# Projecting the last attention's first sequences among the last down steps of the FFN, without a barrier between the two

### What is the reference?

```python
x = layernorm(x + sparse_attention(x))          # 32 heads, top-128 mask
x = layernorm(x + ffn(x))                       # weights unpacked from 4 bits
x = layernorm(x + gqa(x))                       # 32 query heads, 8 key heads of 16
x = layernorm(x + dora(x))                      # (W + B A) / column norm * magnitude

def ffn(x):                                     # 512 -> 1376 -> 512
    gate, up = x @ Wg, x @ Wu
    return (gate * sigmoid(gate) * up @ Wd).astype(float16)

def gqa(x):
    q, k, v = x @ Wq.T, x @ Wk.T, x @ Wv.T
    return softmax(q @ k.T / 4) @ v @ Wo.T + bo
```

### What was edited?

The barrier `ffn_done` is gone. After the last products TensorE transposes two normalised tiles, does the next to last down step, projects K, V and half of Q of the first sequence, does the last down step, and goes on with the projections. ScalarE and VectorE follow the same order, and the last four layer norms lie behind the first sequence's parts. On-chip buffers are laid out anew, so that the projections write over buffers that are dead by then; the weights of Q go over the packed FFN weights and are loaded when Wf is scaled. The spare rows of ks are filled over 4 partitions instead of 32, qs is no longer zeroed there, and the transposed scores contract over 100 rows instead of 128.

Within the FFN, the first step of the later quarters does its down step ahead of its products, the LoRA product and the scaling of Wf are spread over several steps and use bank 3 alone, and additions and statistics of a layer norm lie in steps of their own.

```diff
     def products(s, kind):
...
-                if s == ADAPT + 1 and kind == 0:
-                    pe.wait_ge(sem("effW"), k + 1)
-                if s == ADAPT + 9 and kind == 0 and k == 0:
-                    pe.wait_ge(sem("Wf"), 1)
+                if k == KT - 1 and kind == 0 and ADAPT < s <= ADAPT + KT:
+                    pe.wait_ge(sem("effW"), s - ADAPT)
+                if k == KT - 1 and kind == 0 and s == ADAPT + 9:
+                    pe.wait_ge(sem("colnorm"), 1)
...
     # tensor_ffn, quarter q, step m
+                if q and m == 0:
+                    tensor_down(s - 2, 0)
+                    tensor_down(s - 2, 1)
                 products(s, 0)
-                if s >= 2:
-                    down(s - 2, 0)
+                if s >= 2 and m:
+                    tensor_down(s - 2, 0)
                 products(s, 1)
-                if s >= 2:
-                    down(s - 2, 1)
-                if s == ADAPT:
-                    for k in range(KT):
-                        lora_product(k)
+                if s >= 2 and (m or not q):
+                    tensor_down(s - 2, 1)
+                if ADAPT <= s < ADAPT + KT:
+                    lora_product(s - ADAPT)
...
-        for s in (4 * FM - 2, 4 * FM - 1):
-            down(s, 0)
-            down(s, 1)
-        ffn_done(pe)
...
     # tensor_gqa
-        for step in range(16):
-            sequence_work(0, step, starting=True)
-        for step in range(8):
-            sequence_work(1, step, starting=True)
+        x2_transpose(0)
+        tensor_down(LAST - 1, 0)
+        x2_transpose(1)
+        tensor_down(LAST - 1, 1)
+        for step in range(6, 10):
+            sequence_work(0, step, starting=True)
+        tensor_down(LAST, 0)
+        tensor_down(LAST, 1)
+        for step in range(10, 16):
+            sequence_work(0, step, starting=True)
+        for step in range(10):
+            sequence_work(1, step, starting=True)
         for i in range(AHEAD):
             row_maxima(i)
-            if i < 8:
+            if 2 <= i < 8:
                 sequence_work(1, 8 + i, starting=True)
...
     # scalar_gqa
-        for step in range(16):
+        for step in range(6):
+            sequence_work(0, step, starting=True)
+        inter_hi(LAST)
+        for step in range(6, 14):
+            sequence_work(0, step, starting=True)
+        for t in range(NT - 4, NT):
+            y_half(t)
+        for step in range(14, 16):
             sequence_work(0, step, starting=True)
...
     # vector_ffn
+        def norm_take():
+            dve.wait_ge(sem("adapt_ps"), 2)
+            dve.tensor_copy(colnorm[:], PS[:, YB + KT - 1, :]).then_inc(sem("colnorm"), 1)
+
+        def norm_scale(k):
+            dve.tensor_tensor(Wf[:, k, :], Wf[:, k, :], colnorm[:], ALU.mult).then_inc(sem("Wf"), 1)
...
-                if q and 2 <= m <= 5:
-                    norm(4 * q - 6 + m)
+                if q and 2 <= m <= 9 and m % 2 == 0:
+                    norm_add(4 * q - 5 + m // 2)
+                elif q and 2 <= m <= 9:
+                    vector_layer_stats(1, 4 * q - 5 + m // 2, "ffn")
...
     # vector_gqa
         dve.wait_ge(sem("gqa_tables"), 32)
-        for i in range(2):
-            dve.tensor_copy(ks[i][96:P], kones_f[96:P]...)
-            dve.tensor_scalar(qs[i][96:P]..., 0.0, None, ALU.mult)
         for step in range(16):
             sequence_work(0, step, starting=True)
-        for step in range(8):
+        for t in range(NT - 4, NT):
+            norm_add(t)
+            vector_layer_stats(1, t, "ffn")
+            if t < NT - 2:
+                spare_rows(t - NT + 4)
+            if t == NT - 3:
+                for step in range(8):
+                    sequence_work(1, step, starting=True)
+        for step in range(8, 10):
             sequence_work(1, step, starting=True)
...
     # sync_gqa
-        sync.dma_start(wqkv[:], rows_of(a["wqkv"])).then_inc(sem("wqkv"), 16)
+        sync.wait_ge(sem("Wf"), KT)
+        sync.dma_start(wq, rows_of(a["wqkv"])[:, :, 0:D]).then_inc(sem("wqkv"), 16)
+        sync.dma_start(wkv[:], rows_of(a["wqkv"])[:, :, D:D + 2 * P]).then_inc(sem("wqkv"), 16)
         sync.dma_start(hpar[:], a["hpar"]).then_inc(sem("gqa_tables"), 16)
-        sync.dma_start(kones_f[96:P], a["kones"]).then_inc(sem("gqa_tables"), 16)
+        products_done(sync)
+        sync.dma_start(kones_f[96:100], a["kones"]).then_inc(sem("gqa_tables"), 16)
```

More of the change, by code:

```diff
@@ L184, in build_in @@
     cdiag = wtmp[:].rearrange("p (k n) -> p k n", k=KT)
+    colnorm = sb(ffn, "colnorm", [P, D])
+    nib = sb(ffn, "nib", [P, 512], U16)
+    ints = sb(ffn, "ints", [P, 2, FM, KT, P], F32R)
+    mag = sb(ffn, "mag", [P, KT])
+    ccol = sb(ffn, "ccol", [P, KT])
+    gs16 = sb(ffn, "gs16", [P, 2, FM, KT], F16)
+    gs = sb(ffn, "gs", [P, 2, FM, KT])
     Wdh = sb(ffn, "Wdh", [P, FM, D], F32R)
     Wdl = sb(ffn, "Wdl", [P, FM, D], F32R)
-    nib = sb(ffn, "nib", [P, 512], U16)
     x1h = sb(ffn, "x1h", [P, KT, QUARTER], F32R)
@@ L201, in build_in @@
     gqa = ExitStack()
+    wq = packed[:, 0:KT * D].rearrange("p (k n) -> p k n", k=KT)
+    wkv = sb(gqa, "wkv", [P, KT, 2 * P])
+    x2T = sb(gqa, "x2T", [P, KT, S])
+    khi = sb(gqa, "khi", [P, 2, S], F32R)
+    klo = sb(gqa, "klo", [P, 2, S], F32R)
     hpar = sb(gqa, "hpar", [P, 2])
-    x2T = sb(gqa, "x2T", [P, KT, S])
-    wqkv = sb(gqa, "wqkv", [P, KT, D + 2 * P])
+    mT = sb(gqa, "mT", [KVH * G, P])
     qhi = sb(gqa, "qhi", [P, G, S], F32R)
     qlo = sb(gqa, "qlo", [P, G, S], F32R)
-    khi = sb(gqa, "khi", [P, 2, S], F32R)
-    klo = sb(gqa, "klo", [P, 2, S], F32R)
     khr = sb(gqa, "khr", [P, S], F32R)
     klr = sb(gqa, "klr", [P, S])
-    qs = [sb(gqa, f"qs{i}", [P, KVH // 2, G, S], F32R) for i in range(2)]
-    ks = [sb(gqa, f"ks{i}", [P, KVH // 2, 2, S], F32R) for i in range(2)]
     v32 = [sb(gqa, f"v32{i}", [P, 2, KVH, 32]) for i in range(3)]
+    qs, ks = [], []
+    for i in range(2):
+        qs.append(sb(gqa, f"qs{i}", [P, KVH // 2, G, S], F32R))
+        ks.append(sb(gqa, f"ks{i}", [P, KVH // 2, 2, S], F32R))
+        if i == 0:
+            kones_f = sb(gqa, "kones_f", [P, 2, S])
     gmax = [sb(gqa, f"gmax{i}", [P, 2, KVH // 2, G]) for i in range(2)]
-    kones_f = sb(gqa, "kones_f", [P, 2, S])
-    mT = sb(gqa, "mT", [KVH * G, P])
     mhi = [sb(gqa, f"mhi{i}", [KVH * G, P], F32R) for i in range(2)]
@@ L232, in build_in @@
     TB2, PJ, GS, GT, GY, OUT = 0, 1, 2, 4, 6, 7
+    ALT = (GS, GT)
+    LAST = 4 * FM - 1
     ORDER = (0, 2, 1, 3)
@@ L260, in attention_done, with products_done @@
         eng.wait_ge(sem("prob"), N)
[L262 to L265, removed]
+    def products_done(eng):
+        eng.wait_ge(sem("y"), 8 * (LAST + 1))
     def tensor_index():
@@ L472, in tensor_attention, with tensor_down @@
         attention_done(pe)
+    def tensor_down(s, half):
+        q, m = divmod(s, FM)
+        M = P if m < FM - 1 else FLAST
+        if half == 0:
+            pe.wait_ge(sem("inter_lo"), s + 1)
+            if q == 0:
+                pe.wait_ge(sem("weight_lo"), m + 1)
+        for i in (2 * half, 2 * half + 1):
+            cols = slice(i * P, (i + 1) * P)
+            if m == 0 and q >= 1:
+                pe.wait_ge(sem("y16"), 4 * (q - 1) + i + 1)
+            bank = PS[:, DB + i, :]
+            pe.matmul(bank, inth[s % HELD][0:M, cols], Wdh[0:M, m, :], start=(m == 0), stop=False)
+            pe.matmul(bank, inth[s % HELD][0:M, cols], Wdl[0:M, m, :], start=False, stop=False)
+            ins = pe.matmul(bank, intl[s % HELD][0:M, cols], Wdh[0:M, m, :], start=False, stop=(m == FM - 1))
+            if m == FM - 1:
+                ins.then_inc(sem("down"), 1)
+            elif half == 1 and i == 3:
+                ins.then_inc(sem("down_part"), 1)
     def tensor_ffn():
@@ L496, in products @@
                     pe.wait_ge(sem("y_dve"), 2 * v - 3 + k)
-                if s == ADAPT + 1 and kind == 0:
-                    pe.wait_ge(sem("effW"), k + 1)
-                if s == ADAPT + 7 and kind == 0 and k == 0:
+                if k == KT - 1 and kind == 0 and ADAPT < s <= ADAPT + KT:
+                    pe.wait_ge(sem("effW"), s - ADAPT)
+                if k == KT - 1 and kind == 0 and s == ADAPT + 7:
                     pe.wait_ge(sem("ccol"), 1)
-                if s == ADAPT + 9 and kind == 0 and k == 0:
-                    pe.wait_ge(sem("Wf"), 1)
+                if k == KT - 1 and kind == 0 and s == ADAPT + 9:
+                    pe.wait_ge(sem("colnorm"), 1)
                 pe.matmul(PS[:, YB + k, :], ints[:, kind, m, k, :], x1h[:, k, :], start=True, stop=False)
@@ L505, in products @@
                           stop=True).then_inc(sem("y"), 1)
[L507 to L525, removed]
         def lora_product(k):
[L528 to L531, removed]
+            pe.wait_ge(sem("y_dve"), 4 * (ADAPT + k) + 4)
             if k == 0:
                 pe.wait_ge(sem("lora"), 64)
```

(85 more changed lines are left out.)

27 lines of the change are left out of this document (8 added, 19 removed).

### Where does the old version spend its time?

The page is one execution under the profiler, slowest core; times in us unless marked ns, Lnnn a source line. Parts: engine busy times, 40 slices in busy tenths (PEclk is TensorE's granted clock), DMA queues, the critical chain, the costliest instruction groups (busy, mean ns, idle before and its releaser), DMA issues.

```text
span 1960.0 us, 28410 instructions
## 1 busy us (share of the span) xinstructions
PE 1807.4 (92%) x9920; PEld 1348.2 (69%) x9920; DVE 1318.8 (67%) x3749; ACT 928.7 (47%) x2384; POOL 484.6 (25%) x435
## 2 busy tenths in 40 slices
PE   8989877999999999999997889999958999999986
PEld 7878766787878787888885566777745555555442
DVE  2887877666666666666687988687846656565642
ACT  2222324556656666666564655455413444434431
POOL 0000002333333333343343322020120212221222
PEclk9999989999999999999998999899978999999988
DMA  5000012101010101010000430000022222112200
GB/s 193 13 22 12 12 39 92 44 1 44 1 44 1 44 1 44 1 63 1 1 1 24 110 107 1 1 1 1 1 72 60 56 60 52 33 45 60 56 13 16
DMA packets 47569, 70.65 MB, mean 36 GB/s; under 512 B 7681, under 2 KB 28194, under 8 KB 47428
## 3 DMA queue, kind: packets, MB, share of 16 engines
q1 hardware_dynamic: 47428, 68.84, 12.2%
HBM read 45.19 MB, written 4.23 MB: 25 GB/s over the span
## 4 chain that ended last, share of the span: by engine, by line
PE 63%; DVE 14%; issue 3%; ACT 3%; POOL 1%; DMA 1%; SPq 0%; DVEq 0%; POOLq 0%; ACTq 0%
PE PS L422 4%; PE PS L411 4%; PE PS L692 3%; PE PS L399 3%; PE PS L713 3%; PE PS L617 3%; PE PS L722 3%; PE PS L437 3%; PE PS L681 3%; PE PS L439 3%; PE PS L438 3%; PE PS L660 3%; PE PS L383 2%; PE PS L503 2%; PE PS L504 2%
## 5 line engine op out<-in xcount | busy, mean ns | idle before, releaser
L1583 POOL TENSOR_TENSOR prob<-prob,rsum 128x512 f32<-128x512 f32 (+1 forms) x128 | 190.5, 1488 | 413.5 <-DVE rsum L1253 413.5
L869 ACT ACTIVATE prob<-prob,nmax 128x128 f32<-128x128 f32 (+1 forms) x512 | 225.2, 444 | 0.2 <-DVE nmax L1247 0.2
L1475 DVE TENSOR_REDUCE gmax<-PS 128x2 f32<-128x512 f32 x256 | 164.5, 683 | 75.7 <-PE PS L660 75.7
L1557 POOL TENSOR_TENSOR rstd<-stat,minus_half 128x1 f32<-128x1 f32 x64 | 36.1, 564 | 652.8 <-DVE stat L1130 652.8
L1034 ACT ACTIVATE gp<-PS 128x512 f32<-128x512 f32 x256 | 138.7, 595 | 122.4 <-PE PS L681 122.1
L1247 DVE CUSTOM_DVE_ANT_0 prob<-PS,mask 128x128 f32<-128x128 f32 (+1 forms) x512 | 151.9, 353 | 46.3 <-PE PS L397 44.5
L503 PE MATMUL PS<-x1h,ints 128*128 128x512 f32 x352 | 152.2, 432 | 26.7 <-DVE x1l L1316 9.8
L855 ACT ACTIVATE qtok<-PS 128x256 f32<-128x256 f32 x128 | 49.4, 386 | 206.3 <-DVE r L1225 206.3
L504 PE MATMUL PS<-x1l,ints 128*128 128x512 f32 x352 | 143.4, 407 | 0.0
L876 ACT ACTIVATE pT<-PS 128x512 f32<-128x512 f32 (+1 forms) x128 | 104.0, 813 | 75.5 <-PE PS L411 73.8
L287 PE MATMUL PS<-XT,wq_i 128*128 128x128 f32 x1024 | 120.8, 278 | 0.0
(11 more groups left out here) (195 smaller groups left out, 4488.8 us busy)
## 6 DMA issues: line engine op xcount, KB each, us to landing
wt_o<-in_o_w SPq DMA_DIRECT2D x8, 1024.0 KB, 8.3
qs<-qhi SPq DMA_DIRECT2D x64, 128.0 KB, 2.4
packed<-in_qpack SPq DMA_DIRECT2D x33, 128.0 KB, 2.1
packed<-zeros SPq DMA_DIRECT2D x33, 128.0 KB, 3.0
XT<-in_xT SPq DMA_DIRECT2D x8, 512.0 KB, 3.6
wq_i<-in_wq_i SPq DMA_DIRECT2D x4, 1024.0 KB, 10.9
wt_qn<-in_qnT SPq DMA_DIRECT2D x8, 512.0 KB, 3.7
X<-in_x SPq DMA_DIRECT2D x4, 1024.0 KB, 9.5
```

The source lines that it names most:

```text
L869: ins = act.activation(p, p, ACT.Exp, bias=nmax[i % 3][:, h:h + 1], scale=-1.0, accum_out=psum_[i % 3][:, h:h + 1])
L1475: dve.tensor_reduce(gmax[t % 2][:, :, p2, g], PS[:, GS + a_, :].rearrange("p (h n) -> p h n", h=2), AX.X, ALU.max, negate=True).then_inc(s ...
L1583: pool.tensor_tensor(p, p, rsum[i % 3][:].unsqueeze(2).broadcast_to([P, HC, nk]), ALU.mult).then_inc(sem("prob"), 1)
```

### How fast was the old version?

| | |
|---|---|
| median of 3 runs | 1957.17 us (1953.29 to 1958.75) |
| the profiled execution, its span | 1961.35 us, 1960.0 us |
| TensorE (PE) busy, over the span | 1807.4 us, 92% |
| VectorE (DVE) busy | 1318.8 us, 67% |
| ScalarE (ACT) busy | 928.7 us, 47% |
| GpSimd (POOL) busy | 484.6 us, 25% |
| PE busy, 1330 to 1415 us (last FFN quarter, 85 us) | 81.61 us, granted clock 0.98 |
| PE busy, 1425 to 1445 us (20 us) | 3.34 us, granted clock 0.91, then 0.50 |

### Faster or slower?

Run time went down by 1.7%.

| | before | after |
|---|---|---|
| median (runs, lowest to highest) | 1956.39 us (4, 1953.29 to 1958.75) | 1922.62 us (4, 1919.85 to 1923.45) |
| ratio, 95% interval | | 0.9826, 0.9808 to 0.9843 |
| span of the profiled execution | 1960.0 us | 1922.1 us |

What follows compares the result with a forecast made beforehand. The prediction took a chain of short waits on every engine to bound the handover, with TensorE over 90% busy through the FFN before it. Sum: 1957.2 less 32 (handover) less 8 (FFN) gives 1917 us, range 1902 to 1934.

Steps and rivals of the forecast that it cites:

- The mechanism of the handover: Last FFN product to first transposed score: without the barrier, first-sequence projections go among the last down steps, avoiding norms and loads.
- the 32 forecast: Handover from the last gate/up product to the first transposed score: 47 us for 79, a gain of 32 us.
- the term for TensorE's work up to the last Q part: Handover: two transposes, two down steps, K, V and four Q projections in about 14.5 us, plus 1.5 us of drain.
- The term of the row maxima: Handover, on VectorE before the first transposed score: eight row maxima take about 14 us.
- The other terms: Handover: VectorE's four additions with statistics, two fills and second sequence's parts, about 12.5 us; the maxima's copy, 4.2 us.
- The estimate by the copies: Handover: first Q copy starts at about 1432 us instead of 1462.4, and the 31 us behind it end at 1463.
- the FFN's gain: Inside the FFN: of 9.5 us of TensorE's waits for x1l and Wf, 8 us counted as gained.
- The down step at the quarter starts: Inside the FFN: a down step fills most of the wait for x1l, about 7 of 9.8 us.
- The wait for Wf: Inside the FFN: TensorE's wait of 2.5 us for the scaled weights of the fourth layer goes.
- The slower case: Mixed fixed order holds TensorE at half clock, handover keeps 79 us, single LoRA bank costs FFN some 11: 1968 us; chance 0.03.
- The loop behind: The later loop, after the handover: forecast as unchanged.

### Why was the prediction right, with three terms off?

- **Direction and size were right, the size partly by luck.** The prediction was 1917 us, in a range of 1902 to 1934; the kernel took 1922.6 us, 34 us or 1.7% less than before. The main cause is the order of the work at the handover: with the barrier alone put back the kernel took 1939.9 us, 14.7 us over the changed one, and the handover, from VectorE's product of the next to last FFN step to the first transposed score, rose from 55.3 to 72.2 us (before the change 77.7). The second cause, about as large, is the FFN: with its changes alone undone the kernel took 1939.5 us, 15.7 us over the changed one.
- **The mechanism of the handover was right.** The prediction said that four norms, late loads and fills stood in a chain ahead of the projections, and that the first sequence needs none of them. After the change the last Q part of that sequence is ready 23 us after VectorE takes up the gate product of the last FFN step; before it was 48. TensorE's wait of 12.1 us for a normalised tile is gone, and its granted clock is 1.00 during the projections, where it was 0.51 around the barrier.
- **The handover gained 22 us and not the 32 forecast.** The prediction let the handover begin at 1414.5 us, which it called the last product; it is the point where VectorE takes up the gate product of the last step, and the last product starts only at 1417.7 us. From there to the first transposed score it took 79 us before and 56.5 after (1399.6 to 1456.1); 47 were forecast. The failing step is the term for TensorE's work up to the last Q part, 14.5 us with 1.5 us of drain: it measured 22.9 us. Before the next to last down step can start, the last scalings, the product that it needs and its low part have to pass through VectorE and ScalarE: 5.4 us (1399.6 to 1405.0) that the sum left out, although they had stood in the chain of before as well (1414.5 to 1419.9). TensorE's work itself took 16.7 us for 14.5, 10.4 of them for the K, V and four Q projections (1.73 + 1.78 + 3.46 + 3.47), and the drain 0.9 us.
- **The term of the row maxima was too small as well.** The eight maxima ahead of the first score took 16.3 us for the 14 forecast. In the kernel before, the stretch of 14.0 us up to their end (1475.3 to 1489.3) holds only the last six; the first two had run earlier, at 1468.2 and 1473.8 us. The clock wasn't the reason: it was 0.60 there before and 0.68 after. The other terms held: the norms, fills and second K part were said to take 12.5 us and took 12.4, and the copy of the maxima took 4.1 for 4.2.
- **The estimate by the copies failed in the same way.** It had the first Q copy at 1432 us, 17.5 us behind the mark at 1414.5, and the first transposed score 31 us behind that copy. After the change the copy came 23 us behind the same mark, and the score 33.5 us behind the copy.
- **The FFN gained 14 to 16 us and not 8.** The failing step is that the prediction took the FFN's gain from TensorE's waits for x1l (the low part of a quarter's split input) and for Wf (the scaled weights of the fourth layer) alone. It missed the norms: a step with addition and statistics of a norm took 7.8 us, set by VectorE, against 6.5 for a step without, and TensorE showed a wait of 0.5 us in it. With the norms in one step again the kernel lost 5.5 us by its median and 8.2 us in its FFN steps.
- **The down step at the quarter starts was sized about right:** 7 us were forecast, and undoing it alone cost 8.2 us: three waits of about 2 to 3 us, matmuls of 0.43 us instead of 0.23 behind some of them, and 1.8 us in later steps. The wait for Wf did go, 2.5 to 0.3 us, but with the LoRA products back in one step and Wf scaled in one operation the kernel lost only 0.2 us, since the spread pieces lengthen other VectorE steps.
- **The FFN's parts don't simply add up.** The down step, the norms and the LoRA pieces, undone one by one, cost 8.2, 5.5 and 0.2 us, each uncertain by nearly 5 us, and together 15.7, so the medians don't show it. The lengths of the FFN steps, which agree within 0.7 us between kernels with the same FFN, do: 8.6, 8.2 and 2.8 us, and together 14.8. The largest overlap is in the four steps around the scaling of Wf: there the LoRA pieces and Wf in one step each cost 5.9 us, the norms in one step 0.5, and both together 1.2. Split norms lie on VectorE just ahead of that scaling; besides, TensorE's granted clock fell to 0.51 for 7 us there in the first of these kernels and stayed at 1.00 in the last, and one profile of each doesn't show how steady that is.
- **The slower case didn't come.** VectorE, ScalarE and TensorE in one mixed order didn't hold TensorE at half clock during the projections, and the single bank for LoRA cost nothing measurable.
- **So the total was nearly right because two errors cancelled:** the handover was forecast 10 us too large, the FFN 6 to 8 us too small. The loop behind took 466.0 us for 466.5, unchanged as forecast.

### What carries over to other kernels?

Where two stages meet, look for the first piece of the next stage that doesn't depend on the last of this one, and issue it among the last steps: here that brought 14.7 us, about as much as all rearranging inside the earlier stage. When a stage is cut into equal steps, read the step's length from the starts of one instruction and compare steps with and without an extra piece; TensorE's waits showed 0.5 us where the step lost 1.3. Before spreading a piece over several steps, see which engine bounds them, since a piece that only moves to other full steps brings nothing.

### What did the runs show of the hardware?

A wait of 2 to 3 us of TensorE could cost more than itself. This is the start of quarter 1 in the kernel before, from its chain of waits (start us, us, what ran):

```profile
1163.96 2.40 DVE x1l L1316 x4
1166.36 0.04 issue
1166.41 0.79 PE PS L503
1167.20 0.43 PE PS L504
...
1169.33 0.43 PE PS L503
1169.76 0.24 PE PS L504
1170.00 0.23 PE PS L519
```

And its granted clock in these stretches (PEclk is the third number from the end):

```profile
1163.00:1170.00 7.00, 4.07 (x13) 3.11 (x13) 3.98 (x7) 2.68 (x5) 0.00 (x0) 0.76 0.00 0
1170.00:1180.00 10.00, 10.00 (x45) 8.10 (x44) 7.79 (x13) 5.47 (x10) 0.00 (x0) 1.00 0.00 0
```

TensorE had been idle for 2.9 us. Behind the first matmul six take 0.43 us each before they return to 0.23, 1.2 us on top of the wait. After the change the same stretch runs at 1.00. It isn't so behind every wait: in the kernel before, two idle times of 1.9 us ended at 1263.1 and 1342.3 us; behind the first the granted clock stayed at 1.00 for 7 us, behind the second it was 0.76.

The other surprise was the price of many small copies: 24 issues on one queue, about 0.63 us apart, took 15 us, and with the barrier back all of it stood in the chain. In the changed kernel the first 12 were issued while TensorE still did projections and a down step, and none of the 24 stands in the chain.
